# A recurrent scan with a gate: the first replicas made by TensorE, and the background steps placed anew

### What is the reference?

```python
xn = layernorm(x)                        # x: 8 x 1024 x 128, float32
for direction in (forward, backward):    # the backward one runs over x[:, ::-1]
    dt, B, C = split(xn @ x_proj.T, [32, 48])          # B and C: 16 states
    delta = softplus(dt @ dt_proj.T + bias)            # 1024 x 128
    a  = exp(delta[..., None] * -exp(A_log))           # 1024 x 128 x 16
    bx = delta[..., None] * B[:, :, None, :] * xn[..., None]
    h[t] = a[t] * h[t-1] + bx[t]                       # scan over 1024 steps
    s += sum_over_states(h * C) + D * xn
g = silu(net(xn))      # three layers of +1/-1 weights: 256 -> 512 -> 512 -> 128, relu between
out = x + s * g
```

### Which lines change?

In the opening the replicas of delta and u for channel groups 0 and 1 of the first direction are made by TensorE: a spreading matrix, built by VectorE from the identity in the memory of `x_res`, is multiplied with delta and u into PSUM banks that are not yet in use, and ScalarE (delta) and VectorE (u) copy them to SBUF. ScalarE issues no replicas any more; SyncE issues those of group 2 first. `finish_weights` moves ahead of the softplus, and `keep_busy` adds 13 products of the identity at three places. In the tables, most background steps are asked of TensorE at other units, some spread over more units, and many results are taken at half units. The units whose input term is GpSimd's change from 3, 7, 10, 11, 15 to 3, 6, 7, 11, 15, and the units at which loads, stores and the steps of `AT` happen are moved. The same work is done per batch.

```diff
-    GPSIMD_UNITS = (3, 7, 10, 11, 15)
+    GPSIMD_UNITS = (3, 6, 7, 11, 15)
...
-        (0, (9, 9, 9, 9), (9,), "net1", 2, 0), (0, (10, 10, 10, 10), (10,), "net1", 3, 0),
-        (0, (10,), (10,), "u", 1, 0), (0, (10,), (10,), "u", 1, 1), (0, (11, 11, 12, 12), (12,), "net2", 0, 0),
-        (0, (13, 14), (13, 14), "net0", 1, 1), (0, (14, 15), (14, 15), "net0", 0, 1),
-        (0, (15, 16), (15, 16), "net0", 2, 1), (0, (16, 17), (16, 17), "net0", 3, 1),
-        (1, (17,), (17,), "turn", 0, 0), (1, (17,), (17,), "turn", 0, 1), (1, (18,), (18,), "delta", 0, 0),
-        (1, (19,), (19,), "delta", 0, 1), (0, (20, 20, 20, 20), (20,), "net1", 0, 1),
-        (0, (21, 21, 21, 21), (21,), "net1", 1, 1), (1, (21, 22), (21, 22), "BC", 0, 0),
-        (0, (22, 22, 22, 22), (22,), "net1", 2, 1), (1, (), (23, 23), "log", 0, 0), (1, (), (23, 23), "log", 0, 1),
-        (1, (24, 25), (24, 25), "BC", 0, 1), (0, (25, 25, 25, 25), (25,), "net1", 3, 1),
-        (0, (26, 26, 27, 27), (27,), "net2", 0, 1), (1, (27,), (27,), "u", 0, 0), (1, (27,), (27,), "u", 0, 1),
-        (1, (28, 29), (28, 29), "net0", 0, 0), (1, (29, 30), (29, 30), "net0", 1, 0),
-        (1, (30, 31), (30, 31), "net0", 2, 0), (1, (31, U), (31, U), "net0", 3, 0),
-        (1, (U + 1,), (U + 1,), "delta", 1, 0), (1, (U + 2,), (U + 2,), "delta", 1, 1),
-        (1, (U + 3, U + 4), (U + 3, U + 4), "BC", 1, 0), (1, (U + 4, U + 4, U + 4, U + 4), (U + 4,), "net1", 0, 0),
-        (1, (U + 5, U + 6), (U + 5, U + 6), "BC", 1, 1), (0, (U + 6,), (U + 6,), "store", 0, 0),
-        (0, (U + 6,), (U + 6,), "store", 0, 1), (1, (), (U + 7, U + 7), "log", 1, 0),
-        (1, (), (U + 7, U + 7), "log", 1, 1), (1, (U + 8, U + 8, U + 8, U + 8), (U + 8,), "net1", 1, 0)]
+        (0, (10, 10, 10, 10), (9.5,), "net1", 2, 0), (0, (10, 10, 10, 10), (10,), "net1", 3, 0),
+        (0, (10,), (10,), "u", 1, 0), (0, (11,), (11,), "u", 1, 1), (0, (11, 12, 13, 14), (12,), "net2", 0, 0),
+        (0, (13, 14), (13, 14.5), "net0", 1, 1), (0, (14, 15), (14, 15), "net0", 0, 1),
+        (0, (15, 16), (15, 16), "net0", 2, 1), (0, (16, 17), (17, 17), "net0", 3, 1),
+        (1, (16,), (17.5,), "turn", 0, 0), (1, (18,), (17.5,), "turn", 0, 1), (1, (18,), (18.5,), "delta", 0, 0),
+        (1, (18,), (19,), "delta", 0, 1), (0, (18, 19, 20, 21), (20,), "net1", 0, 1),
+        (0, (20, 20, 20, 21), (20.5,), "net1", 1, 1), (1, (21, 24), (21, 23), "BC", 0, 0),
+        (0, (21, 21, 21, 23), (23,), "net1", 2, 1), (1, (), (23, 23), "log", 0, 0), (1, (), (23, 23), "log", 0, 1),
+        (0, (24, 25, 25, 25), (25,), "net1", 3, 1), (1, (24, 25), (24, 26.5), "BC", 0, 1),
+        (0, (25, 25, 26, 27), (27,), "net2", 0, 1), (1, (27,), (27,), "u", 0, 0), (1, (28,), (27,), "u", 0, 1),
+        (1, (28, 29), (28, 29), "net0", 0, 0), (1, (28, 29), (28.5, 29), "net0", 1, 0),
+        (1, (29, U), (29.5, U), "net0", 2, 0), (1, (29, U + 1), (31, U + 1), "net0", 3, 0),
+        (1, (U + 1,), (U + 1.5,), "delta", 1, 0), (1, (U + 1,), (U + 2,), "delta", 1, 1),
+        (1, (U + 4, U + 5), (U + 4, U + 4), "BC", 1, 0),
+        (1, (U + 4, U + 4, U + 4, U + 5), (U + 4.5,), "net1", 0, 0), (0, (U + 5,), (U + 6,), "store", 0, 0),
+        (1, (U + 5, U + 8), (U + 5, U + 6), "BC", 1, 1), (0, (U + 8,), (U + 7,), "store", 0, 1),
+        (1, (), (U + 6.5, U + 7), "log", 1, 0), (1, (), (U + 7, U + 7), "log", 1, 1),
+        (1, (U + 8, U + 8, U + 8, U + 8), (U + 8,), "net1", 1, 0)]
...
-        statistics=9, aggregate=10, rough_rstd=11, inverse=11, normalise=(13, 16), exp_0=20, small_0=21,
-        store_bc_0=26, softplus_0=24, silu=28, gate_y=U + 3, exp_1=U + 5,
-        small_1=U + 6, skip_term=U + 5, softplus_1=U + 8, store_bc_1=U + 8, load_delta_0=(26, 26, 31, U),
-        load_delta_1=(10, 10, 15, 16), load_u_0=(28, 28, 28, 29), load_u_1=(11, 11, 11, 13), 
-        load_residual=14, load_x=20, store=U + 7, set_ahead=3, sum=3)
+        statistics=10, aggregate=11, rough_rstd=11, inverse=11, normalise=(13.5, 16), exp_0=19.5, small_0=20,
+        store_bc_0=23, softplus_0=24, silu=28, gate_y=U + 4, exp_1=U + 4.5,
+        small_1=U + 5, skip_term=U + 6, softplus_1=U + 7, store_bc_1=U + 4, load_delta_0=(27, 26, 29, 31),
+        load_delta_1=(11, 10, 14, 17), load_u_0=(27, 27, 27, 30), load_u_1=(11, 10, 12, 12), 
+        load_residual=10, load_x=22, store=U + 3, set_ahead=3, sum=3)
...
@@ -183,6 +184,7 @@
 
         first = h[:, NH - 1, :]
         xp_sb = first[0:R + 2 * S, 0:2 * D].rearrange("w (d c) -> w d c", d=2)
+        spread = x_res
         dtT = first[0:R, 2 * D:4 * D].rearrange("r (d c) -> r d c", d=2)
         dt_sb = first[:, 4 * D:4 * D + 2 * R].rearrange("p (d r) -> p d r", d=2)
         second = h[:, NH - 2, :]
@@ -229,6 +231,8 @@
         e_ready = sem("e_ready")
@@ -395,13 +399,13 @@
             def first_batch():
 
                 store_bc(0, 0)
-                for g in range(2):
-                    load_delta(0, 0, g)
+                after(sp, delta_ready, 1)
+                spread_block(sp, d_rep, delta, slot_of(D_TWICE, 0, 2), 2, d_rep_loaded)
+                after(sp, u_ready, HALVES)
+                spread_block(sp, u_rep, u, slot_of(U_TWICE, 0, 2), 2, u_rep_loaded)
                 sp.wait_ge(bc_stored, 16)
                 spread_set(C_rep[:, 0, :], 0, S, C_rep_loaded[0])
                 spread_set(B_sb[:], 0, 0, B_sb_loaded)
-                spread_block(sp, d_rep, delta, slot_of(D_TWICE, 0, 2), 2, d_rep_loaded)
-                after(sp, u_ready, HALVES)
                 spread_block(sp, u_rep, u, slot_of(U_TWICE, 0, 3), 3, u_rep_loaded)
                 spread_block(sp, d_rep, delta, slot_of(D_TWICE, 0, 3), 3, d_rep_loaded)
                 spread_set(C_rep[:, 1, :], 0, S + SL, C_rep_loaded[1])
@@ -684,12 +688,18 @@
                 for s in range(first, last):
                     if (now and s <= UNITS) or (following and s > UNITS):
                         decay_half(*((i, s - 1) if s <= UNITS else (i + 1, s - 1 - UNITS)), 1)
-                    if s == UNITS + 1 and not now:
-                        spread_block(act, u_rep, u, slot_of(U_TWICE, 0, 2), 2, u_rep_loaded)
                     others(i, sec, s - 0.5, now, following)
                     if (now and s < UNITS) or (following and s >= UNITS):
                         decay_half(*((i, s) if s < UNITS else (i + 1, s - UNITS)), 0)
+                    if s == UNITS and not now:
+                        take_first(d_rep, 1, 3 * HALVES, d_rep_loaded)
                     others(i, sec, s, now, following)
+
+            def take_first(rep, slot, earlier, loaded):
+
+                for half in range(HALVES):
+                    act.wait_ge(first_rep_full, earlier + half + 1)
+                    act.copy(rep[:, slot, cols(half)], y[:, cols(half)]).then_inc(loaded[slot], 16 * SL // HALVES)
 
             def first_batch():
 
@@ -711,9 +721,8 @@
                 for half in range(HALVES):
                     n = SETUP + 2 * HALVES + half
                     evacuate(0, "BC", 0, half, n % 2, n // 2)
-                act.wait_ge(u_ready, HALVES)
-                for g in range(2):
-                    spread_block(act, u_rep, u, slot_of(U_TWICE, 0, g), g, u_rep_loaded)
+                take_first(d_rep, 0, 0, d_rep_loaded)
+                act.wait_ge(u_rep_loaded[0], 16 * SL)
 
             first_batch()
             units(-1, opening, UNITS, UNITS + LEAD, now=False)
@@ -740,6 +749,10 @@
                 dve.tensor_scalar(minus_ident[:].rearrange("p (n r) -> p n r", r=2 * S),
                                   ones.unsqueeze(1).to_broadcast([P, QUADS, 2 * S]), -1.0, None, ALU.mult)\
                     .then_inc(minus_ready, 1)
+                for g in range(2):
+                    last = dve.tensor_copy(spread[:, g, :].rearrange("k (c r) -> k c r", r=SL),
+                                           ident[:, g * CH:(g + 1) * CH].unsqueeze(2).to_broadcast([P, CH, SL]))
+                last.then_inc(spread_ready, 1)
 
             def statistics(b):
                 after(dve, x_loaded, 16 * (b + 1))
@@ -880,6 +893,8 @@
                         after(dve, xn_ready, HALVES * (i + 1))
                     if not on_gpsimd(s) and ((now and s < UNITS) or (following and s >= UNITS)):
                         input_term(*((i, s) if s < UNITS else (i + 1, s - UNITS)))
+                    if s == UNITS and not now:
+                        take_first_u(1, 2, [bank[:] for bank in work])
                     if (now and s <= UNITS) or (following and s > UNITS):
                         scan(*((i, s - 1) if s <= UNITS else (i + 1, s - 1 - UNITS)), 1)
                     if (now and s < UNITS) or (following and s >= UNITS):
@@ -904,10 +919,17 @@
                 aggregate()
                 prepare_projections()
                 normalise_first()
+                finish_weights()
                 for half in range(HALVES):
                     first_high_bc(half)
                 first_softplus()
-                finish_weights()
```

(42 more changed lines are left out.)

### What did one profiled run look like?

The page is one execution under the profiler, slowest core; times in us unless marked ns, Lnnn a source line. Parts: engine busy times, 40 slices in busy tenths (PEclk is TensorE's granted clock), DMA queues, the critical chain, the costliest instruction groups (busy, mean ns, idle before and its releaser), DMA issues.

```text
span 1019.2 us, 11303 instructions
## 1 busy us (share of the span) xinstructions
PE 737.7 (72%) x2476; PEld 317.1 (31%) x2476; DVE 878.8 (86%) x923; ACT 678.4 (67%) x1097; POOL 869.0 (85%) x417
## 2 busy tenths in 40 slices
PE   5377777768767777777768777777787877868754
PEld 2133323323233332423224233242323424233311
DVE  5489899898989989899798988989888898789894
ACT  5377777677765867667676776667767577675552
POOL 3199989998989898898898988899988999789795
PEclk9579798988889788897778877797878977888786
DMA  2836646392744728365362845538264471734620
GB/s 48 211 104 165 208 114 181 102 255 81 180 161 127 222 70 235 97 171 200 100 193 81 208 149 138 156 100 255 83 172 153 116 228 62 213 111 126 199 83 21
DMA packets 71680, 149.69 MB, mean 147 GB/s; under 512 B 12904, under 2 KB 38376, under 8 KB 71664
## 3 DMA queue, kind: packets, MB, share of 16 engines
q1 hardware_dynamic: 71088, 147.95, 50.8%
q10 hardware_dynamic: 576, 1.57, 0.7%
HBM read 76.07 MB, written 6.29 MB: 81 GB/s over the span
## 4 chain that ended last, share of the span: by engine, by line
PE 38%; ACT 21%; DVE 18%; issue 16%; POOL 2%; ACTq 2%; DMA 1%; DVEq 1%; SPq 0%; POOLq 0%
DVE h L869 13%; PE work L1013 10%; ACT decay L564 9%; PE y L967 7%; PE work L1020 4%; PE work L1003 3%; PE work L989 3%; ACT h_hi L615 2%; PE work L1007 2%; PE work L993 2%; PE y L975 2%; ACT bc L609 1%; PE work L998 1%; ACT x_in L639 1%; PE work L983 1%
## 5 line engine op out<-in xcount | busy, mean ns | idle before, releaser
L869 DVE TENSOR_TENSOR_SCAN h<-decay,h 128x512 f32<-128x512 f32 x512 | 613.4, 1238 | 73.3 <-ACT decay L564 67.8
L511 POOL TENSOR_TENSOR ch<-h,C_rep 128x1024 f32<-128x1024 f32 x256 | 601.9, 2367 | 87.3 <-DVE h L869 79.8
L564 ACT ACTIVATE decay<-d_rep,neg_A 128x512 f32<-128x512 f32 x512 | 343.6, 687 | 136.0 <-DVE h L869 107.4
L847 DVE TENSOR_TENSOR h<-u_rep,B_rep 128x1024 f32<-128x1024 f32 x176 | 211.5, 1202 | 24.3 <-PE B_rep L956 12.6
L498 POOL TENSOR_TENSOR h<-u_rep,B_sb 128x1024 f32<-128x1024 f32 x80 | 189.0, 2362 | 47.7 <-DMA u_rep<-u 37.8
L967 PE MATMUL y<-ch,gather 128*32 128x512 f32 x1024 | 156.4, 739 | 31.7 <-POOL ch L511 31.7
L1013 PE MATMUL work<-h_hi,w 128*128 128x512 f32 x256 | 129.9, 507 | 18.7 <-DVE delta L830 16.2
L1013 PE MATMUL work<-h_lo,w 128*128 128x512 f32 x256 | 122.9, 480 | 0.0
L1007 PE MATMUL work<-h_hi,minus_sign 128*128 128x512 f32 x64 | 38.3, 599 | 74.8 <-ACT h_hi L615 74.0
L592 ACT ACTIVATE h<-work,s_net 128x512 f32<-128x512 f32 x64 | 43.6, 682 | 71.4 <-PE work L1013 71.4
L1003 PE MATMUL work<-xnT,w 128*128 128x512 f32 x128 | 84.1, 746 | 5.7 <-DVE skip_diag L801 5.7
(11 more groups left out here) (98 smaller groups left out, 673.7 us busy)
## 6 DMA issues: line engine op xcount, KB each, us to landing
d_rep<-delta SPq DMA_DIRECT2D x256, 128.0 KB, 3.5
C_rep<-bc_rows SPq DMA_DIRECT2D x64, 512.0 KB, 4.0
B_sb<-bc_rows SPq DMA_DIRECT2D x64, 512.0 KB, 4.5
u_rep<-u SPq DMA_DIRECT2D x244, 128.0 KB, 2.8
x_in<-in_x SPq DMA_DIRECT2D x8, 512.0 KB, 6.0
x_res<-in_x SPq DMA_DIRECT2D x8, 512.0 KB, 6.9
out<-x_res SPq DMA_DIRECT2D x16, 256.0 KB, 2.3
bc_rows<-bc SPq DMA_DIRECT2D x16, 128.0 KB, 2.4
```

The lines of the kernel that those rows point to most:

```text
L511: pool.tensor_tensor(ch[:, s % NCG, :], h[:, s % NH, :], C_rep[:, t % RING, :], ALU.mult)\
L564: act.activation(decay[:, k, :], d_rep[:, slot, steps(s, k)[1]], ACT.Exp, scale=neg_A[:, d, at:at + 1])\
L847: dve.tensor_tensor(h[:, s % NH, :], u_rep[:, slot, :], B_rep[:], ALU.mult).then_inc(bx_ready, 1)
L869: dve.tensor_tensor_scan(into, a, into, initial, ALU.mult, ALU.add).then_inc(scanned[k], 1)
```

### How long did it take before?

| | |
|---|---|
| time, median of 3 runs | 1031.96 us (1031.15 to 1032.39) |
| the profiled execution: its own time, its span | 1021.07 us, 1019.2 us |
| busy PE / PEld | 737.7 us (72%) / 317.1 us (31%) |
| busy DVE | 878.8 us (86%) |
| busy ACT | 678.4 us (67%) |
| busy POOL | 869.0 us (85%) |
| DVE scans, line 869, x512 | 613.4 us, 1238 ns each |
| POOL times C, line 511, x256 | 601.9 us, 2367 ns each |
| ACT decays, line 564, x512 | 343.6 us, 687 ns each |
| TensorE's granted clock, mean | 0.826 of full speed |

### What did the forecast say?

VectorE's scans set the pace, with neither VectorE (86%) nor GpSimd (85%) saturated, both waiting on short chains through TensorE and ScalarE. 1032 - 4 (opening) - 4 (steady batches) = 1024 us, between 1009 and 1034.

### Faster or slower?

The kernel now needs 3.6% less time.

The changed kernel takes 992.0 us (median of 4 runs, 990.34 to 995.55) against 1031.56 us, a ratio of 0.9644 (95% interval 0.9597 to 0.9692): 39.6 us less, where 8 were forecast. The two profiled executions differ by only 28 us (spans 1019.2 and 991.2); why the timed difference is larger is part of the explanation.

The account below looks back on a forecast made before the run.

Parts of the forecast that it names:

- The steady batches: Seven batches together: spreading TensorE's products and issuing them a unit earlier removes one or two VectorE waits; 4 us less.
- The opening: Kernel start: TensorE products replace replica transfers of groups 0 and 1, so scans and GpSimd start sooner; 4 us less.
- The other side: Each batch: new TensorE products before the sums of states cost 1 us, kernel 1035 us; chance of slower 0.15.

### Why was the prediction wrong?

**The main cause.** Of the gain of 39.6 us some 29 come from the new tables for the steady batches, and what these take away is a fall of TensorE's clock at a critical place. The traced execution of the kernel before has batches of two lengths, short ones of 119.3 us and long ones of 122.8 (its first one apart, which holds the opening). TensorE stood 1.86 and 1.14 us ahead of unit 24 of the long batches, its granted clock fell from 1.00 to 0.50 (2.4 to 1.2 GHz) for 10 us, and in these 10 us lay the last layers of the net, on which VectorE waits before it can make u. Units 24 to 27 took 17.7 us there, against 13.9 in a short batch, which is the whole difference between the two lengths. One moved pair of products is enough to take this away. With nothing changed in the kernel before but the first two products of one step of the net's second layer (net1 3,1), asked at unit 24 instead of 25, the clock stayed at 1.00 over units 24 to 27 of all seven batches ahead of the last, and the kernel took 1001.7 us instead of 1029.7. The ratio of that comparison is 0.978 with a wide interval (0.965 to 0.990), since the kernel before scattered from 1015.8 to 1033.9 us; with two more steps moved beside the pair it was 0.971 (0.966 to 0.976). With those two steps, the net's last layer and u, moved and the pair left where it was, the clock fell and the kernel took 1029.9 us. So for the kernel before, the cause is shown with the pair and without it. That the same pair does it in the changed kernel is not shown: with most of TensorE's steps back at their old units in the changed kernel, the pair among them, the clock still stayed at 1.00 over units 24 to 27. Which entry of the new tables keeps it up there is open.

**The steady batches, forecast at 4 us.** This is the step that failed: the term was right in direction and about seven times too small. The prediction named the right wait, 3.55 us for the copy of xn that u is made from, but explained it by the order and the unit of the products ("a unit earlier may take away one or two of these"), and gave the seven batches half a microsecond each. All new tables on the old opening took 999.6 us, 29 us less than before; the one pair alone took 28 off. That the sum needed the clock could have been read beforehand: four records of net2, the net's last layer, took 3.75 us in the batch whose waits were quoted, and 1.95 us in an earlier batch of the same trace, and the batches of one trace had two lengths.

**The baseline.** The profiled execution of before held three short batches, and its own time was 1021.07 us; timed runs of the same kernel lie between 1015.8 and 1033.9 us, mostly near 1030. Three short batches instead of long ones are 3 x 3.5 = 10.5 us, which accounts for most of the difference between 28 us in the two traces (spans 1019.2 and 991.2) and 39.6 in the medians. The other timed runs have no trace, so their number of long batches is not shown, but their mean granted clock fits: 0.824 to 0.827 in six runs of 1020 to 1021 us, as in the profiled one, and 0.808 to 0.816 in those above 1030. The prediction put the loss of 7 x 3.5 = 25 us nowhere, since it took the length of a batch, about 123 us, as one number.

**The opening, forecast at 4 us.** The mechanism held: TensorE's replicas take the place of the transfers, and GpSimd's start comes forward with them. The places in the trace are first scan at 33.92 us (forecast 31.5 to 33), unit 2's input term at 38.5 (41), GpSimd's first work at 37.9 (44 to 45). The first scan is later than forecast because "four products in 3.75 us" was a misreading: a float32 product of 128x512 leaves two records, so these were two products. The four products ahead of the first scan took 5.7 us, the first two of them 3.75 at clock 0.50. GpSimd is sooner than forecast, and SyncE issued the block copies faster: the three groups of four up to GpSimd's own took 2.44, 2.52 and 2.53 us, where in the kernel before its own group took 4.63 and the one behind it 4.86. Why they were issued faster was not tested. With the new tables the opening is worth 7.5 us (999.6 without it, 992.0 with it; 6.4 by the ratios to before, 7.7 by the two traces), so this term was about half of what it should have been. With the old tables it was worth nothing clear (1026.9 us, ratio 0.9976, interval over 1). In its trace a lead of 2.8 us was gone where the clock fell in the first batch, which it had not done in the trace of before. An estimate for a kernel before whose batches are all long, 1019.2 + 10.5 = 1029.7 us, is 2.8 us above the 1026.9 us of that trace, so the lead may be there and be smaller than the scatter of the kernel before.

**The other side.** That new products would stand before the sums of states and cost 1 us a batch did not happen as a whole: all batches (117.8 to 119.6 us) became about as short as the short ones of before. But the table is not free of losses: against before, units 1, 4 and 19 became 1.6, 1.6 and 2.3 us longer on average, and units 5, 22 and 27 became 1.6, 1.8 and 2.5 us shorter; some of that is work that moved (the gating of y from unit 3 to 4, an input term from VectorE to GpSimd at unit 22). Against a short batch of before (119.3 us) the new table gains only some 0.4 us.

**The rest of the table.** It is held together by its details: every half unit rounded up makes 1051.9 us, GpSimd's old units 1003.5, TensorE's old units 1016.4. None of them says what the detail is worth by itself; the one pair alone is nearly as fast as all tables together (1001.7 and 999.6). With TensorE's old units the order of the products counts as well as the clock: TensorE stood 4.5 to 4.9 us for a result in unit 4 of long and short batches alike, and the unit took 7.5 to 7.7 us instead of 5.0. A clock that stayed low for longer made 1.8 of the 4.1 us between that kernel's batches of 123 us and its one batch of 118.9; the rest of them was not followed. So the kind of reason that the prediction gave, order and unit, is at work in the tables, though it was not what made the gain.

The Trainium skill, in "TensorE: Matmul & The Clock Gate", section "HAM oscillation — how this bites in real kernels", tells of a kernel whose products are parted by waits for DMA, so that the clock is halved again for each tile and the cost is paid every time. The trace agrees in kind: the granted clock is 0.50 behind the waits of 1.86 and 1.14 us, in four of seven batches, though the waits here are for VectorE and ScalarE, not for DMA.

### What carries over to other kernels?

When a wait ends in TensorE work, compare the duration of the same products at several places of the trace and look at the granted clock of that stretch before explaining the wait by order; if the clock is low there, look for the gap ahead of it and move work that exists already into it. The mean clock of the whole kernel does not tell: it was 0.826 here before and after. Before taking an average over the rounds of a loop, list each round's length: two lengths in one trace may explain a scatter of a per cent between runs, and point at a gap that can be closed. A lead won at the start can be taken back by a later stretch that has two lengths, so test opening and loop together as well as apart.

### What did the runs show of the hardware?

- One program shows both patterns in one execution. In the trace of before three batches were short and then all four others long, and with the opening alone all were long. It is not a lock in every kernel: in the changed kernel with TensorE's old units one batch of 118.9 us stood among those of 123. The gap ahead of unit 24 was 1.86 + 1.14 us in the long batches and 0.69 + 1.14 us in the short ones. There TensorE had been running later, because its clock was low for 6.8 us from unit 21 on instead of 3.4.
- A fall of the clock need not cost anything. In the kernel before, unit 16 of the batches behind the first runs at 0.50 and takes 3.42 us, as do units 8, 12 and 13, which run mostly at 1.00. In the changed kernel the clock is 0.50 for a part of units 0, 1, 4, 15 to 18 and 23 in most batches, the mean is 0.826 as before, and the traced execution is 28 us shorter.
- The granted clock can't be trusted at the start of a trace. Between 14.6 and 18.4 us of before, ahead of the first change on record at 19.5 us, it reads 1.00, but four records of the product with w_delta took 3.75 us, as four records of the same size did at 0.50 later (3.75 us at 618.9 us), against 1.95 us at 1.00.
- Behind the 13 added products of the identity, in the kernel after, the same four records of w_delta took 2.29 us and u was multiplied at 24.87 instead of 26.20 us, but the clock was 0.50 again between 24 and 28 us, when the first replicas ran. What the 13 products are worth in time was not tested.
